# An attention and FFN block with an fp4 FFN: loops written out, one load reordered, and ScalarE's centring and output copies moved

## The diff under test

The loops over batches of all engines become Python loops, so that their bodies stand in the program once for each batch; so does the FFN's. The load of the next batch's first group of q and k is issued ahead of the third group's maxima instead of behind them. ScalarE's second centring, of four tiles, is done for two tiles in unit 17 and for the other two at the head of the following unit. The copy of a group's outputs out of PSUM stands behind the second outer exponential instead of behind the exponential of the middle heads.

```diff
--- before.py
+++ after.py
@@ -353,7 +353,7 @@
 
             for j in range(QT):
                 step(0, j, lambda d: j + d >= 0)
-            with eng.Fori(1, B - 1) as i:
+            for i in range(1, B - 1):
                 for j in range(QT):
                     step(i, j, lambda d: True)
             for j in range(QT):
@@ -568,9 +568,9 @@
                 sp.dma_start(GA, mod_d[b, 2 * D:3 * D].partition_broadcast(P)).then_inc(ga_loaded, 16)
                 if not last:
                     qk_out(b + 1, 0)
+                    qk_in(b + 1, 0)
                 m_in(b, 2)
                 if not last:
-                    qk_in(b + 1, 0)
                     qk_out(b + 1, 1)
                     qk_in(b + 1, 1)
                 m_in(b, 3)
@@ -585,7 +585,7 @@
             sp.wait_ge(mods_stored, 32)
             sp.wait_ge(su_ready, 20)
             sp_window(0, True, True, False)
-            with sp.Fori(1, B - 2) as b:
+            for b in range(1, B - 2):
                 sp_window(b, False, True, False)
             sp_window(B - 2, False, False, False)
             preparation_done(sp)
@@ -800,7 +800,7 @@
                 pool.wait_ge(h_loaded[g], 16)
             for u in range(4):
                 add_bias(0, u)
-            with pool.Fori(0, B - 2) as b:
+            for b in range(0, B - 2):
                 window(b, True)
             window(B - 2, False)
             def f_rstd(t):
@@ -1063,6 +1063,8 @@
 
             def attend(b, u, last, prep=False):
                 nb, v, n = unit(b, u)
+                if u == 2 and 0 < b < B - 1:
+                    centre_in(Xn, 2 * b - 1, ALL[2:4], ln_xn)
                 for o in range(2):
                     if bias_on_pe(v, o):
                         act.wait_ge(st_outer[o], n + 1)
@@ -1070,6 +1072,8 @@
                     else:
                         act.wait_ge(biased_outer[o], biases_on_dve(nb, v, o))
                         exp_biased(PT[:, v % 2, o, :], exp_outer[o])
+                    if o == 1 and u >= QT and u % QT == 0:
+                        evac_out(b, u // QT - 1)
                     if not last or not late(b, u + 1):
                         copy_middle(*unit(b, u + 1)[0:2], o + 1)
                 if late(nb, v):
@@ -1077,8 +1081,6 @@
                 else:
                     act.wait_ge(biased_pool, 2 * n + 2)
                 exp_biased(middle(v % QT), exp_pool)
-                if u >= QT and u % QT == 0:
-                    evac_out(b, u // QT - 1)
                 if not last and UNITS - 2 <= u:
                     t = u - UNITS + 2
                     take_values(b + 1, t, misc(b, f"v{t // 2}"))
@@ -1096,7 +1098,7 @@
                         act.wait_ge(misc_ready, misc(b, "xT1") + 1)
                     centre_in(X, 2 * b, ALL[2 * (u - 6):][:2], ln_xhat)
                 if prep and u == 17:
-                    centre_in(Xn, 2 * b + 1, ALL, ln_xn)
+                    centre_in(Xn, 2 * b + 1, ALL[0:2], ln_xn)
 
             ALL = range(QT)
 
@@ -1109,7 +1111,7 @@
                 copy_middle(0, 0, j)
             for u in range(2):
                 attend(0, u, False)
-            with act.Fori(0, B - 2) as b:
+            for b in range(0, B - 2):
                 window(b, True)
             window(B - 2, False)
             def f_evac_xT(t, s):
@@ -1446,7 +1448,7 @@
 
             for u in range(3):
                 attend(0, u, False, False)
-            with dve.Fori(0, B - 2) as b:
+            for b in range(0, B - 2):
                 window(b, True)
             window(B - 2, False)
             def f_stats(i, j):
@@ -1835,7 +1837,7 @@
             score_T(0, 0, 2)
             for u in range(2):
                 attend(0, u, False)
-            with pe.Fori(0, B - 1) as b:
+            for b in range(0, B - 1):
                 for u in range(2, UNITS + 2):
                     attend(b, u, False)
```

## The computation

```python
h = _layernorm(x) * (1 + ca) + sa
# attention: layernorm again, tok_k, tok_q, tok_v = split(xn @ w_tok.T)
attn = (einsum('bqhd,bkhd->bhqk', tok_q, tok_k) + pos_attn[None]) / scale
attn = softmax(attn + transpose(bias, (2, 0, 1))[None])
x = x + ga * einsum('bhqk,bkhd->bqhd', attn, tok_v).reshape(B, S, D)
h = _layernorm(x) * (1 + cb) + sb
# FFN, fp4_linear quantizes both operands in blocks of 16
x = x + gb * fp4_linear(silu(fp4_linear(h, w_gate)) * fp4_linear(h, w_up), w_down)
```

## The kernel as it stood

| what | value |
|---|---|
| time, median of 3 runs (lowest to highest) | 942.03 us (940.26 to 944.14) |
| the profiled execution: time, span | 938.07 us, 936.0 us |
| busy over the span: PE, DVE, ACT, POOL | 84%, 87%, 70%, 71% |
| busy of the 66 us from 272 to 338 us: PE, DVE, ACT, POOL | 57.20, 58.91, 59.90, 57.15 us |
| busy of the 66 us from 734 to 800 us (FFN): PE, DVE | 65.34, 62.73 us |
| issue to landing, median: store to qk_d, load from qk_d, maxima to QS | 2.1, 2.7, 1.7 us |
| instruction loading over DMA | 0.40 MB in 49 packets |

### Its profile

How to read it: one execution, slowest core, us unless ns; L and a number is a source line. 1 busy time by engine, 2 the same in 40 slices (tenths; PEclk the granted TensorE clock), 3 DMA queues, 4 the chain that set the end, 5 groups by cost and what they waited for, 6 DMA issues and landing times. The chain is left out here.

```text
span 936.0 us, 18400 instructions
## 1 busy us (share of the span) xinstructions
PE 789.8 (84%) x4020; PEld 348.7 (37%) x4020; DVE 818.7 (87%) x2146; ACT 659.2 (70%) x1283; POOL 667.9 (71%) x689
## 2 busy tenths in 40 slices
PE   3545888889988988988988988987679999999996
PEld 1222222323323332332322323321245565556664
DVE  2799899989988988988988988998589999999983
ACT  3341699989998998998998898985544454444441
POOL 2357687988987987987987987682366666666662
PEclk9876899999999999999999999997999999999999
DMA  8886212122122132122122112120022212211210
GB/s 298 273 273 188 64 35 80 59 85 74 53 93 71 36 101 77 42 97 70 55 97 68 57 62 71 55 85 13 6 74 60 61 49 84 70 60 37 90 40 23
DMA packets 58235, 76.90 MB, mean 82 GB/s; under 512 B 8168, under 2 KB 48752, under 8 KB 58176
## 3 DMA queue, kind: packets, MB, share of 16 engines
q1 hardware_dynamic: 53120, 63.74, 22.3%
q10 hardware_dynamic: 5056, 12.59, 3.8%
HBM read 58.08 MB, written 17.97 MB: 81 GB/s over the span
## 5 line engine op out<-in xcount | busy, mean ns | idle before, releaser
L1354 DVE CUSTOM_DVE_ANT_0 PS<-PS,arena 128x512 f32<-128x512 f32 x512 | 342.7, 708 | 2.9 <-PE PS L1728 2.5
L1728 PE MATMUL PS<-KS,QS 112*128 112x512 f16 x512 | 198.0, 394 | 49.3 <-DMA KS<-qk_d 25.5
L1047 ACT ACTIVATE PT<-PT 128x512 f32<-128x512 f32 (+1 forms) x288 | 206.4, 719 | 11.0 <-DVE PT L1380 9.8
L1380 DVE TENSOR_TENSOR PT<-PS,arena 128x512 f32<-128x512 f32 x224 | 153.5, 687 | 45.4 <-PE PS L1765 32.7
L1765 PE MATMUL PS<-QS,KS 114*128 114x512 f16 x512 | 165.5, 386 | 22.4 <-ACT PM L1055 10.8
L697 POOL TENSOR_TENSOR PT<-PT,arena 128x512 f32<-128x512 f32 x120 | 151.8, 1273 | 23.6 <-ACT PT L1055 23.4
L1782 PE MATMUL PS<-PT,Vc 128*32 128x512 f32 x768 | 139.1, 615 | 23.7 <-ACT OT L1044 13.6
L697 POOL TENSOR_TENSOR PM<-PM,arena 128x512 f32<-128x512 f32 x120 | 150.5, 1271 | 9.1 <-ACT PM L1055 9.1
L1860 PE MATMUL PS<-WGU,Vn 128*128 128x512 f16 (+1 forms) x576 | 126.0, 365 | 5.2 <-DVE arena L1564 2.9
L1728 PEld LDWEIGHTS PS<-KS,QS 112*128 112x128 f16 x512 | 49.6, 97 | 204.1 <-DVE mx L1354 92.2
L1901 PE MATMUL PS<-WDN,arena 128*128 128x256 f32 (+1 forms) x384 | 100.7, 392 | 1.9 <-ACT arena L1157 1.9
(11 more groups left out here) (174 smaller groups left out, 1357.7 us busy)
## 6 DMA issues: line engine op xcount, KB each, us to landing
qk_d<-QHL SPq DMA_DIRECT2D x32, 256.0 KB, 2.1
QS<-qk_d SPq DMA_DIRECT2D x64, 128.0 KB, 2.7
KS<-qk_d SPq DMA_DIRECT2D x64, 128.0 KB, 2.7
arena<-rows_h ACTq DMA_DIRECT2D x4, 1792.0 KB, 11.6
X<-x SPq DMA_DIRECT2D x8, 512.0 KB, 3.6
MODL<-mod_d SPq DMA_DIRECT2D x16, 256.0 KB, 3.6
wraw<-x SPq DMA_DIRECT2D x8, 512.0 KB, 3.6
x_d<-wraw SPq DMA_DIRECT2D x8, 512.0 KB, 2.9
```

The costliest lines, as they stand in the source:

```text
L1047: nc.scalar.activation(p, p, ACT.Exp).then_inc(done, 1)
L1354: nc.vector.tensor_tensor_reduce(out=score_bank(N_S * g + t), in0=score_bank(N_S * g + t), in1=G[:, HG * g + t // QT, x0:x0 + S][:, ::-1], ...
L1380: nc.vector.tensor_tensor(PT[:, u % 2, o, :], psT[:, o, :], H32[:, HG * g + OUTER[o], y0:y0 + S][:, ::-1], ALU.add)\
L1728: nc.tensor.matmul(score_bank(N_S * g + t), QS[0:ROWS_S, h, P * qt:P * (qt + 1)], KS[0:ROWS_S, h, :], start=True, stop=True).then_inc(s_re ...
```

## Timing with the edit

Change in run time: +2.0%.

The change made the kernel slower: 963.75 us, median of 4 runs (956.79 to 968.13), against 943.09 us for the kernel before beside it; the ratio is 1.0202, with a 95% interval of 1.0146 to 1.0258, so the direction is clear, and the size is about 2%. The profiled execution, with 956.79 us the fastest of the four, has a span of 954.9 us.

What follows compares the result with a forecast made beforehand. VectorE was taken to set the pace in attention. From 942 us, 12 came off for the loop jumps, 2 went back for ScalarE and 1 came off in the FFN: 931 us, 8 in 10 between 922 and 938.

Steps and rivals of the forecast that it cites:

- The output copy only swaps places with an exponential: ScalarE in attention: the earlier output copy only changes places with an exponential; given nothing in the sum.
- Writing the loops out removes 2.4 us of VectorE at each jump: VectorE's attention loop: 2.39 us late at the jump back, 12.0 us over five jumps; removing them saves about 12 us.
- the two stops: VectorE in each attention batch: 2.39 us at its loop's jump back, and 2.04 us waiting for scores from TensorE.
- The give-back: ScalarE in attention, busy 59.90 of 66 us, more than VectorE, was let take back 2 us of the gain.
- Straight-line code might stop VectorE: Code loading stops VectorE 2.4 us twice in eight windows: 38 us lost against 12 won, about 968 us; slower 0.06.
- The load put ahead of the maxima moves the wait but keeps it: Reordered q and k load: maxima follow later, so VectorE's second stop stays within 0.3 us; if gone, 10 us more.
- Splitting the centring takes a burst off ScalarE: ScalarE's centring of four tiles in attention: splitting it takes a burst off that engine; given nothing in the sum.
- The FFN gains 1 us: FFN loops written out: TensorE is nearly full there, so only 1 us of gain was counted.

## Looking back

### Why the prediction was wrong

The change was forecast to save 11 us and cost 21. The main cause: the output copy that ScalarE does sooner takes 0.3 us of idle time out of GpSimd, in which VectorE used to do a small step. That step, 128 x 4 elements with both operands in SBUF, then finds GpSimd busy with a row of steps that read SBUF, and stays open for 4.67 us instead of 0.15 us, in each of six batches: 6 x 4.5 = 27 us more busy time of the engine that sets the pace. The whole change took 963.75 us against 943.09; with the copy alone put back it took 931.22 us, so that the copy costs 32.5 us; moved alone in the kernel before, it brought that kernel from 943.97 to 961.60 us. Making GpSimd wait for VectorE's step, with the copy still early, took off 21.4 us.

That the two engines stand in each other's way is what the Trainium skill states in "SBUF — State Buffer", section "Who interferes with whom": "A DVE instruction with two SBUF inputs contends with a GpSimd instruction that reads SBUF", and what counts is which of them is issued first. By the Trainium skill's "SBUF — State Buffer", section "SBUF: two separate sides", the other is blocked for the whole of that one instruction. The traces agree for the same step at the first centring of each batch, which ends within 0.1 us of GpSimd's instruction (0.35 to 0.61 us). In unit 17 VectorE was held through five instructions of GpSimd in a row, 4.67 us, although none of them is longer than 1.3 us; there the measurement decides.

Point by point:

- **The output copy only swaps places with an exponential, so it is worth nothing.** This is the step that failed: a term put at nothing, which measured 32.5 us between the whole change and the change with the copy put back. No work was removed, as forecast. But the copy moved into 0.29 us in which ScalarE waited for TensorE, so that all that ScalarE does after it in that unit came sooner, the copy of the maxima with it, and with that GpSimd's next row of steps. VectorE, which the sum took to be stopped by nothing but its jump and TensorE, lost the gap that it used. The prediction looked at no row of GpSimd.
- **Writing the loops out removes 2.4 us of VectorE at each jump, 12 us in all, of which ScalarE takes back 2.** The direction was right, and the two stops are where it read them, though they are not the only ones: the batch from 251.5 us has three shorter ones of 0.3 to 0.9 us. With nothing but the loops written out the kernel took 935.00 us against 943.97 (ratio 0.9891, 0.9848 to 0.9934). The give-back was larger than reckoned: a batch became only 1 us shorter where nothing else disturbed it. TensorE waits 1.46 us for ScalarE behind its four centring steps near there, as it did before (1.35 to 1.46 us), and without the jump VectorE runs up to it and waits 0.67 and 0.53 us for scores. Over six batches 1 us each makes 6 us; the other 3 us of the 9 were not traced.
- **Straight-line code might stop VectorE, at 968 us.** The time came out near this, but not for this reason; the match is chance. The kernel with its loops alone written out shows no such stop of VectorE and is faster. The loading does cost by another way, which the prediction did not have. Where a load of instructions met the transfer of q, k or the maxima, TensorE waited 2.7 to 3.3 us instead of 1.5 to 2.1, and the batch was 2 to 6 us longer: two batches of five in the trace with the loops alone, two in the one with GpSimd's wait, none in those of the whole change and of the copy put back. That the load is the cause is read from their falling together, four times of four; no run moved it.
- **The load put ahead of the maxima moves the wait but keeps it, within 0.3 us.** Right by the traces, nearly: with the loops alone written out TensorE waits 1.56 to 1.80 us for k in the undisturbed batches; with the new order too and the copy put back it waits 1.58 to 2.00 us for the maxima, which now go last. VectorE's stop of 2.0 us becomes two, of 0.99 and 0.67 us. The batches are 70.7 to 71.0 us long with the new order, and 70.7 to 70.9 us where undisturbed without it. The order was not run by itself.
- **Splitting the centring takes a burst off ScalarE.** Wrong, though it was priced at nothing. The end of unit 17 and the head of the next unit stand side by side in ScalarE's queue, so the four steps still run in one row. ScalarE with the copy put back:

```profile
325.27 2.06 ACT L1061 ACTIVATE Xn<-Xn,nm,rs 128x256 f32<-128x256 f32 x4
```

- **The FFN gains 1 us.** Not seen: from 720 to 900 us TensorE was busy 178.42 of 180 us before and 179.99 us with the loops written out alone, but from the first to the last matmul of its down projection it took 235.9 us before, 237.3 us in that run and 234.6 us with the copy put back. A gain of 1 us would be lost in that spread.

Without the moved copy the change comes to 931.22 us, which is the time that was forecast, but in part by luck: the loops gave 9 us, and not the 10 of the sum plus 1 in the FFN, and the remaining 3.8 us between 935.00 and 931.22 come with the load order and the split centring, which were put at about nothing. The trace with the loops alone has two batches lengthened by instruction loads, 1.9 and 2.6 us over the longest of the others, and the one with the copy put back has none, so the 3.8 us may be those.

Of the copy's 32.5 us, the profiled executions show 24.9 (spans of 954.9 and 930.0 us); that of the change was its fastest run. In these two traces, the five batches from one hold to the next are 3.2 to 4.3 us longer each with the copy early, 19.6 us in sum, with the fall of TensorE's clock to 0.50 behind each hold in it; so not all of a hold's 4.5 us lengthens its batch. Behind the last hold come the rest, with a second one of 1.56 us instead of 0.48 us at the centring of an FFN tile in attention's last batch; what each of them costs was not measured. Of the 11 us by which the kernel with GpSimd's wait stays above the one with the copy put back, its two batches with the long waits, 3.30 and 3.06 us, hold 8 to 9 by its one trace: they are 2.8 and 5.3 us longer than the longest of the other three, and 3.3 and 5.8 us longer than the shortest.

### What to carry to other kernels

When an engine becomes free sooner, follow what it releases to every engine, and look there for a short step that lives in somebody's idle time. An instruction on VectorE with two operands in SBUF can be held through a whole row of GpSimd's SBUF steps (4.67 us here): put it where GpSimd surely waits, or make GpSimd wait for it; a wait of 0.7 us before the row took off 21 us here. A group whose mean jumps with the same shape and count, here from 368 to 2519 ns, is the sign of such a hold: on the engine held it hides in busy time, and idle time shows only on the engines behind it, as in TensorE's 4.2 us of waiting for VectorE's maxima.

### What the runs showed of the hardware

- A VectorE instruction that came 0.13 us behind GpSimd was held for 4.67 us, until GpSimd itself paused for a result of its own; five instructions in a row did not let it in. In one batch of the run in which the copy alone was moved, with the same 0.13 us, it got in at the first boundary, in 0.31 us; so did the same step at the first centring of every batch (0.35 to 0.61 us), and the FFN tile's centring of 1.54 to 1.56 us. What decides between the two was not found.
- The jump back of VectorE's loop showed as a stop of 2.2 to 2.7 us at each turn; without it the batch was 1 us shorter. From 140 to 560 us ScalarE, GpSimd and TensorE's matmuls have no stop without a releaser; what their own jumps cost was not taken apart.
- With the loops written out instructions were loaded in 87 packets instead of 59. Where one of the profile's queue q8 fell on a transfer that TensorE waited for, the store to qk_d took 3.8 us to land instead of 2.1, or the maxima 3.2 instead of 1.8.
- After TensorE had stood still for 4.05 us its granted clock was at 0.50 for more than 2 us. After the waits for the maxima in the same trace, 1.5 to 1.9 us each, it stayed at 1.00; in the run with GpSimd's wait it fell after one of 1.93 us as well, and stayed at 1.00 after one of 2.10 us.
